# The output bias of an attention block added by two matmuls per tile in place of a VectorE add, and its stores on two semaphores

### What does this kernel compute?

```python
# x: (2, 16384, 1024); per core 4096 tokens; 16 heads of 64; window of 7 tokens
def attn(xn):
    q, k, v = xn @ w_q + b_q, xn @ w_k + b_k, xn @ w_v + b_v
    scores = einsum('bhsd,bhskd->bhsk', q, k_win) / 8      # k_win, v_win: tokens s-3 .. s+3
    p = softmax(scores)                                    # outside the sequence: -inf
    out = einsum('bhsk,bhskd->bhsd', p, v_win)
    return out @ w_o + b_o

def ffn(xn, weight):
    scale = max(mean(abs(weight)), 1e-5)
    w_ternary = clip(round(weight / scale), -1, 1)
    return einsum('bsi,oi->bso', xn, w_ternary * scale)

xn = layernorm(x)
return x + attn(xn) + ffn(xn, weight)
```

### Which lines change?

The bias row is no longer broadcast to 128 partitions at the start. Each tile's output projection begins with two matmuls that multiply a row of ones (1 x 122) with `brow` (1 x 512 each), and the sixteen others accumulate onto them. The second VectorE add and the drain before it are gone. Stores alternate between two semaphores, so that a store waits for the landing of the one two tiles earlier.

```diff
# stage_O_proj
-            wait_ev("tensor", "s", ("brofull",))
+            wait_ev("tensor", "v", ("brow",))
             wait_ev("tensor", "s", ("atT_ev", i))
             [wait("tensor", c0, v0) for (c0, v0) in w_ready_pairs["wo"]]
+            for jh in range(2):
+                op("tensor", (lambda ii, j2: (lambda e: e.matmul(
+                    p_of[0:tsz_of(ii), 512 * j2:512 * j2 + 512],
+                    ones_c[0:1, 0:tsz_of(ii)], brow[0:1, 512 * j2:512 * j2 + 512],
+                    start=True, stop=False)))(i, jh))
             for kc in range(8):
                 for jh in range(2):
...
-                        start=(k2 == 0), stop=(k2 == 7))))(i, kc, jh, osl)
+                        start=False, stop=(k2 == 7))))(i, kc, jh, osl)
# stage_O_res
             if i >= 2:
-                wait("vector", "st", 16 * (i - 1))
+                jj = i - 2
+                wait("vector", "st" if jj % 2 == 0 else "st2", 16 * (jj // 2 + 1))
                 wait_ev("vector", "g", ("out2", i - 2))
-            wait_ev("vector", "s", ("brofull",))
-            op("vector", (lambda ii, o2: (lambda e: e.tensor_add(
+            inc("vector", "v", (lambda ii, o2: (lambda e: e.tensor_add(
                 osb[0:tsz_of(ii), o2 * H:(o2 + 1) * H],
                 p_of[0:tsz_of(ii), 0:H],
-                ffn_sb[0:tsz_of(ii), (ii % 2) * H:((ii % 2) + 1) * H])))(i, osl))
-            drn("vector")
-            inc("vector", "v", (lambda ii, o2: (lambda e: e.tensor_add(
-                osb[0:tsz_of(ii), o2 * H:(o2 + 1) * H],
-                osb[0:tsz_of(ii), o2 * H:(o2 + 1) * H],
-                wtern[0:tsz_of(ii), 0:H])))(i, osl), key=("out1", i))
+                ffn_sb[0:tsz_of(ii), (ii % 2) * H:((ii % 2) + 1) * H])))(i, osl), key=("out1", i))
...
-            dma("gpsimd", "st", (lambda ii, o2: (lambda e: e.dma_start(
+            dma("gpsimd", "st" if i % 2 == 0 else "st2", (lambda ii, o2: (lambda e: e.dma_start(
# emit_brow, once
-            wait("tensor", "v", evt[("brow",)])
-            for jh in range(2):
-                f = (lambda j2: (lambda e: e.matmul(
-                    p_of[0:128, 512 * j2:512 * j2 + 512],
-                    onesrb[0:1, 0:128], brow[0:1, 512 * j2:512 * j2 + 512],
-                    start=True, stop=True)))(jh)
...
-            wait("scalar", "t", evt[("brofmm",)])
-            wait_ev("scalar", "t", ("wfT_t", 7))
-            inc("scalar", "s", lambda e: e.copy(wtern[:, 0:H], p_of[:, 0:H]),
-                key=("brofull",))
# the end
-        wait("gpsimd", "st", 16 * NT)
+        wait("gpsimd", "st", 16 * ((NT + 1) // 2))
+        wait("gpsimd", "st2", 16 * (NT // 2))
```

More of the change, by code:

```diff
@@ L64, in build_program @@
     prog = {e: [] for e in ("sync", "gpsimd", "tensor", "vector", "scalar")}
-    cnt = {"t": 0, "v": 0, "s": 0, "g": 0, "lx": 0, "lr": 0, "w1": 0, "w2": 0, "st": 0, "wg": 0, "w3": 0}
+    cnt = {"t": 0, "v": 0, "s": 0, "g": 0, "lx": 0, "lr": 0, "w1": 0, "w2": 0, "st": 0, "st2": 0, "wg": 0, "w3": 0}
     evt = {}
@@ L140, in build_program @@
         ones_c = _st.enter_context(nc.sbuf_tensor("ones_c", [1, TS], BF16))
-        onesrb = _st.enter_context(nc.sbuf_tensor("onesrb", [1, 128], BF16))
         ones128 = _st.enter_context(nc.sbuf_tensor("ones128", [128, 1], F32))
@@ L163, in build_program @@
         S_WG = _st.enter_context(nc.semaphore("s_wg"))
+        S_ST2 = _st.enter_context(nc.semaphore("s_st2"))
         S_W3 = _st.enter_context(nc.semaphore("s_w3"))
         block = _st.enter_context(nc.Block())
-        sems = {"t": S_T, "v": S_V, "s": S_S, "g": S_G, "lx": S_LX, "lr": S_LR, "w1": S_W1, "w2": S_W2, "st": S_ST, "wg": S_WG, "w3": S_W3}
+        sems = {"t": S_T, "v": S_V, "s": S_S, "g": S_G, "lx": S_LX, "lr": S_LR, "w1": S_W1, "w2": S_W2, "st": S_ST, "st2": S_ST2, "wg": S_WG, "w3": S_W3}
         def xnt_ap():
@@ L191, in build_program @@
         op("vector", lambda e: e.memset(ones_c[0:1, :], 1.0))
-        op("vector", lambda e: e.memset(onesrb[0:1, :], 1.0))
         op("vector", lambda e: e.memset(ones128[:, :], 1.0))
```

### What did one profiled run look like?

The page is one execution under the profiler, slowest core; times in us unless marked ns, Lnnn a source line. Parts: engine busy times, 40 slices in busy tenths (PEclk is TensorE's granted clock), DMA queues, the critical chain, the costliest instruction groups (busy, mean ns, idle before and its releaser), DMA issues.

```text
span 911.1 us, 21061 instructions; the slowest of 8 cores (902.2 to 911.1 us)
## 1 busy us (share of the span) xinstructions
PE 740.0 (81%) x7776; PEld 540.7 (59%) x7776; DVE 381.5 (42%) x738; ACT 364.4 (40%) x538; POOL 98.8 (11%) x72
## 2 busy tenths in 40 slices
PE   0003035889999999999999999999999999999982
PEld 0002025647777777777777777777777777767651
DVE  4168113324444444444444444444444444444322
ACT  1103233444444444444444444544444444444320
POOL 0000000001111111111111111111111111111112
PEclk9999976989999999999999999999999999999996
DMA  1455893111222222222222222222222221111211
GB/s 38 122 189 185 264 293 124 52 48 41 70 70 71 70 70 72 70 70 70 75 81 72 70 71 71 70 70 71 70 70 71 70 72 70 65 46 53 64 54 35
DMA packets 20529, 77.02 MB, mean 85 GB/s; under 512 B 1855, under 2 KB 1991, under 8 KB 20430
## 3 DMA queue, kind: packets, MB, share of 16 engines
q1 hardware_dynamic: 15582, 58.89, 18.3%
q0 software_dynamic: 4848, 16.78, 6.3%
HBM read 58.89 MB, written 16.78 MB: 83 GB/s over the span
## 4 chain that ended last, share of the span: by engine, by line
DMA 67%; PE 22%; DVE 4%; issue 2%; ACT 1%; DVEq 1%; POOL 1%; SPq 0%; ACTq 0%; POOLq 0%
DMA xl<-x 59%; PE p_qk L483 7%; PE p_of L734 4%; PE p_qk L704 4%; PE p_qk L648 4%; DMA wstage<-wf 3%; DMA wstage<-wk 1%; DMA wstage<-wo 1%; DMA wstage<-wv 1%; DVE gsc L307 1%; DMA wstage<-wq 1%; PE p_sc L762 1%; DVEq L940 1%; DVE gsc L303 1%; PE p_sc L599 1%
## 5 line engine op out<-in xcount | busy, mean ns | idle before, releaser
L830 POOL TENSOR_TENSOR osb<-osb,xr 122x1024 f32<-122x1024 f32 (+1 forms) x34 | 79.9, 2349 | 784.7 <-DVE osb L824 784.7
L483 PE MATMUL p_qk<-xnt,wq_b 128*128 128x122 bf16 (+1 forms) x2176 | 130.2, 218 | 32.3 <-DVE wk_b L238 28.1
L483 PEld LDWEIGHTS p_qk<-xnt,wq_b 128*128 128x128 bf16 x2176 | 121.2, 99 | 41.5 <-issue 41.5
L483 PE MATMUL p_qk<-xnt,wk_b 128*128 128x122 bf16 (+1 forms) x2176 | 123.7, 218 | 21.2 <-DVE qmo L534 20.8
L483 PEld LDWEIGHTS p_qk<-xnt,wk_b 128*128 128x128 bf16 x2176 | 118.1, 98 | 28.5 <-issue 28.4
L704 PE MATMUL p_qk<-wfT_b,xnt 128*122 128x512 bf16 (+1 forms) x544 | 123.6, 380 | 9.9 <-DVE xnt L449 5.3
L734 PE MATMUL p_of<-wo_b,atT 128*122 128x512 bf16 (+1 forms) x544 | 128.6, 392 | 3.5 <-DVE osb L824 2.1
L623 DVE TENSOR_TENSOR au_buf<-e_buf,mk_sb 128x976 bf16<-128x976 bf16 (+1 forms) x68 | 56.0, 823 | 167.1 <-ACT e_buf L612 167.1
L648 PE MATMUL p_qk<-wv_b,xnt 128*128 128x512 bf16 (+1 forms) x544 | 124.6, 383 | 0.1
L530 ACT CAST qme<-p_qk 64x488 bf16<-64x488 f32 (+1 forms) x86 | 39.1, 478 | 177.1 <-PE p_qk L496 170.7
L734 PEld LDWEIGHTS p_of<-wo_b,atT 128*122 128x122 bf16 (+1 forms) x544 | 74.6, 138 | 52.0 <-issue 10.0
(11 more groups left out here) (85 smaller groups left out, 655.8 us busy)
## 6 DMA issues: line engine op xcount, KB each, us to landing
xl<-x SPq DMA_DIRECT2D x33, 488.0 KB
xr<-x SPq DMA_DIRECT2D x33, 488.0 KB
out<-osb POOLq DMA_DIRECT2D x33, 488.0 KB, 7.8
wstage<-wf SPq DMA_DIRECT2D x8, 1024.0 KB, 6.9
wstage<-wq SPq DMA_DIRECT2D x8, 512.0 KB, 4.4
wstage<-wk SPq DMA_DIRECT2D x8, 512.0 KB, 6.0
wstage<-wv SPq DMA_DIRECT2D x8, 512.0 KB, 6.2
wstage<-wo SPq DMA_DIRECT2D x8, 512.0 KB, 5.9
```

The source lines that it names most:

```text
L483: f = (lambda pp, m2, k2, c2, r2, wb2, st2, sp2: (lambda e: e.matmul(p_qk[0:128, c2:c2 + psz_of(pp)], wb2[0:128, k2 * H + 128 * m2: k2 * H ...
L830: inc("gpsimd", "g", (lambda ii, s2, o2: (lambda e: e.tensor_add(osb[0:tsz_of(ii), o2 * H:(o2 + 1) * H], osb[0:tsz_of(ii), o2 * H:(o2 + 1) ...
```

### How fast was the old version?

| what | value |
|---|---|
| time, median of 2 runs | 910.92 us (909.71 to 912.14) |
| profiled execution | 912.66 us; span of the profile 911.1 us |
| spans of the cores | 902.2 to 911.1 us |
| granted clock, mean of a core | 0.970 to 0.976 |
| TensorE (PE) busy | 740.0 us, 81% of the span |
| VectorE (DVE) busy | 381.5 us, 42% |
| ScalarE (ACT) busy | 364.4 us, 40% |
| GpSimd (POOL) busy | 98.8 us, 11% |
| store of a tile, issue to landing | 7.8 us |

### Faster or slower?

The edit cost 1.0% of the run time.

| what | before | after |
|---|---|---|
| time, median | 911.88 us (10 runs) | 921.93 us (11 runs) |
| ratio after / before, 95% interval | | 1.0103, 1.0082 to 1.0124 |
| spans of the cores in the profile | 902.2 to 911.1 us | 911.5 to 920.4 us |
| TensorE busy | 740.0 us | 756.6 us |
| VectorE busy | 381.5 us | 330.7 us |

The change makes the kernel 1.0% slower, about 9.4 us (0.0103 x 911.9). One run of each kernel (1007.9 and 1041.5 us) is left out of the ratio, since in such runs the cores of a die show a lower granted clock, 0.82 to 0.84 in the longer one. The extra TensorE busy time is 16.6 us, and the VectorE busy time is 50.8 us lower; neither is the 9.4 us.

A forecast was written before the change was run, and what follows sets the result against it. The prediction took TensorE to bound the steady stretch, busy 98.26 of 100 us. Its terms were 910.9 + 21 for 34 tiles - 3 for start and end = 929 us; it predicted 928 us, range 921 to 936.

The forecast's parts named there:

- the reason given: Steady stretch: TensorE is full, busy 98.26 of 100 us, and two matmuls of 512 columns join each of 34 output projections.
- The sum: Whole kernel: 910.9 + 21 for the tiles - 3 for start and end = 929 us, 1.9% slower.
- The price of the two matmuls: Output projection: 0.45 us for two matmuls plus 0.17 us for one gap, 0.62 us per tile, about 21 us in 34 tiles.
- those idle moments lie before other matmuls, not before this projection: Steady stretch: rejects the case of the pair filling TensorE's idle time, about 0.37 us per tile, without a gap, about 911 us.
- The VectorE add: Steady tile: the removed add of 1.23 us ends long before TensorE needs its PSUM bank, so removal gives nothing back.
- Start and end: Start: the 1.4 us wait for ScalarE's broadcast-row copy goes; end: last second add, some 1.3 us with drain; together about 3 us.
- The split of the stores: Steady stretch: two store semaphores change nothing, since stores are a tile apart.

### Why was the prediction right, and where its sum was not?

The forecast was 928 us, 1.9% slower, in a range of 921 to 936 us. The time measured is 921.93 us, 1.0% slower. The direction was right, and for the reason given. The size lies only 0.9 us inside the low edge of the range, and that is in part luck: two terms were off by 8 us and by 3 us, both towards too slow, and the costs of the first and last tiles, which the sum did not have, made up for 2 to 3 us. The sum itself came to 929 us, 2.0% and not 1.9% above 910.9 us.

- **The main cause of the slowdown, shown.** TensorE is busy 98 of 100 us in the steady stretch, and the change puts two matmuls per tile on it. With those two alone added to the kernel before, everything else kept (so that it adds the bias twice), the kernel took 927.6 us, 1.7% over the kernel before; with them alone taken out of the kernel after (so that it adds no bias), 905.8 us, 0.7% under the kernel before. The tile went from 21.51 to 21.90 us by the pair and back to 21.52 us without it.
- **The price of the two matmuls (the pair).** The forecast was 0.62 us per tile: two plain matmuls at 0.226 us and 0.17 us for one gap, read from a bias matmul of four rows elsewhere in the kernel. With the stall described next taken out of both kernels, the tiles are 21.20 and 21.90 us: 0.70 us. Mechanism and size hold, slightly low: there are two gaps, one ahead of the pair and one behind it. When the pair got 128 rows, 127 of them zero, its tile fell to 21.65 us and the kernel to 911.4 us, no slower than before. So 0.25 us of the pair's price was the change between one row and 128 in the weights, and the other 0.45 us its 1024 columns.
- **The step that failed: "those idle moments lie before other matmuls, not before this projection".** That is no reason against the give-back, since an idle moment behind the projection takes up the pair as well. One lay right behind it: attention times v waited for ScalarE's copy of the ternary product and for the second half of the masked scores, both of which ended 0.33 us before TensorE went on in a tile read at 500 us. With these two waits placed where the data is needed, the kernel before took 902.1 us and a tile 21.20 us in place of 21.51 us: the stall was 0.31 us per tile. Which of the two waits held it is not separated. The pair pushes the projection's end past it, so that 0.70 us of work costs 0.39 us. Over 34 tiles that is 0.39 x 34 = 13 us in place of the 21 us of the forecast. With the two waits moved in the kernel after, nothing was gained (921.8 us): the pair had used the stall up.
- **The VectorE add.** The forecast said that its 1.23 us per tile give nothing back in the steady stretch. With the add kept beside the pair the tile was 21.91 us against 21.90 us: right.
- **Start and end.** The forecast was 3 us given back. With the pair left out, the rest of the change gave 0.70%, 6.4 us: 3.0 us at the start and 2.7 us at the end by the traces. Two things were missed. At the end the last projection waits for the second add of the tile before, 2.12 us before the change and 0.92 us after it, so the add of 1.2 us is saved twice. At the start not only the 1.35 us wait goes: around it the granted clock fell from 2.4 to 1.2 GHz on six of eight cores before, and on none of them without the pair, so that the first projection took 3.64 us as a mean over the cores in place of 5.24 us. In the kernel after it fell on two cores, the two slowest among them, and the mean was 4.09 us.
- **The sum.** The pair alone is +1.73% (15.8 us: 13 us in 34 tiles as above, the rest where the first and last tiles have no stall or run at the lower clock; that split is argued and not shown), the rest -0.70% (6.4 us), together +1.03%, as measured.
- **The split of the stores** over two semaphores was not tried by itself, so that it is free is argued: a store lands in 7.8 us, tiles are 21.5 us apart, and GpSimd issues the store 0.62 us after its add in both kernels, the last one too. In the kernel before, the profile names a store once as what a VectorE add waited for, in the last tile. But that add began 0.32 us after the modelled end of its projection (898.86 and 899.18), the same 0.32 us as in the kernel after (909.60 and 909.92), where the projection is named.

The Trainium skill, page "TensorE: Matmul & The Clock Gate", section "LDWEIGHTS (loading the stationary operand)", says that the time of a weight load goes by its columns and not by its rows. The trace agrees: the load of 1 x 122 weights takes 128 ns and that of 128 x 122 weights 134 ns. The row count costs in another way here: the load of one row is not hidden under the matmul of 128 rows ahead of it, and neither is the load behind it.

### What carries over to other kernels?

Work moved to a full engine costs its own length less the stall that follows it, so look at the wait behind the place of insertion as well as ahead of it, and at the weight-load queue, where a matmul row's modelled end hides it. Then ask whether that stall could be removed outright: here moving two waits gave 1.1%, more than the change cost. A matmul of one row amid matmuls of 128 costs a gap at both ends (0.25 us together here); padding it with zero rows took them away, and the kernel was then as fast as before the change, not faster.

### What did the runs show of the hardware?

- Between matmuls of 128 rows the next weights load about 0.2 us ahead of their own matmul, under the running one, and 512 columns take 0.216 us at 2.4 GHz (the pair of 128 rows: 0.43 us). Weights of one row behind a matmul of 128, and weights of 128 rows behind a matmul of one, begin to load only with their own matmul (505.94 and 505.95 us, 506.51 and 506.51 us), after 0.39 us of idle weight load each time, 8.9 us in 23 tiles. Weights of 122 rows behind a matmul of 128 load 0.22 us ahead as well.
- In the kernel before, TensorE waits 1.47 and 1.35 us shortly ahead of the first projection. On six of eight cores the granted clock fell from 2.4 to 1.2 GHz around it, for 3.4 or 6.8 us, and the projection took 4.98 to 6.60 us; on the other two it did not fall, and the projection took 3.64 us. With the second wait gone it fell on two cores of eight.
- A busy share of 98% on TensorE held a removable stall of 0.31 us in each 21.5 us tile. The matmul rows are modelled to overlap it; the weight-load rows show it.
- With the stall gone, the kernel before was busy 98.92 of 100 us from 500 to 600 us against 98.26: the share moved 0.7 points, and the tile 1.4%.
